# Full f32 products for a GEGLU layer and the q and k projections, in place of three products of rounded parts

### What does this kernel compute?

```python
# layer 0, its feed-forward part: hn is (1024, 128), geglu_w is (128, 1024)
hn = _layernorm(t, ln3_g, ln3_b)
gp = hn @ geglu_w + geglu_b
a, gate = (gp[..., :4 * c], gp[..., 4 * c:])
ff = a * jax.nn.gelu(gate, approximate=False) @ dense_w + dense_b
...
# layer 1, attention of 8 heads of 16 over 256 tokens, for each of 4 images
t = t + _L1_attn_ref(_ln_t(t), wq, wk, wv, wproj)
    q = heads(x @ wq.T)
    k = heads(x @ wk.T)
    v = heads(x @ wv.T)
    attn = jnp.einsum('bhnd,bhmd->bhnm', q, k) * SCALE
    attn = jax.nn.softmax(attn, axis=-1)
    out = jnp.einsum('bhnm,bhmd->bhnd', attn, v)
...
# then the experts, top 2 of 16
t = t + _L1_ffn_ref(_ln_t(t), gate_weight, w1, w2)
```

### Which lines change?

The GEGLU and the projections of queries and keys each become one product of the f32 tiles. All parting goes: 16 GpSimd operations on the weights, two ScalarE activations and two VectorE subtractions for `hn`, and the same for `z1`. TensorE waits for `hn` and `z1` themselves. Four tiles of 1024 f32 columns are no longer allocated.

```diff
@@ GpSimd
-            wqk = w_sb[:, WAT["wq"][0]:WAT["wk"][1]]
-            quarter = 2 * GE * P // 4
-            for w, high, low, parted in ((W("geglu"), geglu_h, geglu_l, geglu_parted),
-                                         (wqk, wqk_h[:, :], wqk_l[:, :], wqk_parted)):
-                for n in range(4):
-                    cols = slice(n * quarter, (n + 1) * quarter)
-                    nc.gpsimd.tensor_tensor(high[:, cols], w[:, cols], one_c[:, 0:1].to_broadcast([P, quarter]),
-                                            ALU.mult).then_inc(parted, 1)
-                    pool.wait_ge(parted, 2 * n + 1)
-                    nc.gpsimd.tensor_tensor(low[:, cols], w[:, cols], high[:, cols].bitcast(F32),
-                                            ALU.subtract).then_inc(parted, 1)
@@ ScalarE
-                nc.scalar.activation(half(hn_h, h), ps[:, 4 + h, :], ACT.Identity,
-                                     scale=V("ln3_g"), bias=V("ln3_b")).then_inc(hn_h_ready, 1)
                 ln_out(lns["ln3"], 4, hn, V("ln3_g"), V("ln3_b"), (h,))
...
                 act.wait_ge(lns["lna"]["turned"], 4 * (h + 1))
-                nc.scalar.activation(half(z1_h, h), ps[:, 4 + h, :], ACT.Identity).then_inc(z1_h_ready, 1)
                 ln_out(lns["lna"], 4, z1, halves=(h,))
@@ VectorE
-                if n < 2:
-
-                    dve.wait_ge(lns["ln3"]["out"], n + 1)
-                    nc.vector.tensor_tensor(half(hn_l, n), half(hn, n), half(hn_h, n).bitcast(F32),
-                                            ALU.subtract).then_inc(hn_l_ready, 1)
...
-            def z1_rest(h):
-
-                dve.wait_ge(lns["lna"]["out"], h + 1)
-                nc.vector.tensor_tensor(half(z1_l, h), half(z1, h), half(z1_h, h).bitcast(F32),
-                                        ALU.subtract).then_inc(z1_l_ready, 1)
...
-                if k == 0:
-                    z1_rest(1)
...
-            z1_rest(0)
@@ TensorE
-            pe.wait_ge(geglu_parted, 8)
-
             def geglu_step(n):
                 h, j = n // GE, n % GE
-                pe.wait_ge(hn_h_ready, h + 1)
+                pe.wait_ge(lns["ln3"]["out"], h + 1)
...
-                    nc.tensor.matmul(ps[:, bank, :], geglu_h[:, cols], half(hn_h, h), start=True, stop=False)
-                    nc.tensor.matmul(ps[:, bank, :], geglu_l[:, cols], half(hn_h, h), start=False, stop=False)
-                    pe.wait_ge(hn_l_ready, h + 1)
-                    nc.tensor.matmul(ps[:, bank, :], geglu_h[:, cols], half(hn_l, h), start=False, stop=True).then_inc(done, 1)
+                    nc.tensor.matmul(ps[:, bank, :], W("geglu")[:, cols], half(hn, h)).then_inc(done, 1)
...
-                pe.wait_ge(z1_l_ready, b // 2 + 1)
+                pe.wait_ge(lns["lna"]["out"], b // 2 + 1)
                 for j in range(2):
                     at_w = AH * HROWS * of_keys + (2 * g + j) * P
-                    for n, (w, z) in enumerate(((wqk_h, z1_h), (wqk_l, z1_h), (wqk_h, z1_l))):
-                        ins = nc.tensor.matmul(ps[:, 6 + of_keys, j * HW:(j + 1) * HW], w[:, at_w:at_w + P],
-                                               z[:, b * HW:(b + 1) * HW], start=(n == 0), stop=(n == 2))
+                    ins = nc.tensor.matmul(ps[:, 6 + of_keys, j * HW:(j + 1) * HW], wqk[:, at_w:at_w + P],
+                                           z1[:, b * HW:(b + 1) * HW])
                 ins.then_inc(qk_mm, 1)
...
-            pe.wait_ge(z1_h_ready, 1)
-            pe.wait_ge(wqk_parted, 8)
```

More of the change, by code:

```diff
@@ L221, in build @@
         with ExitStack() as rounded:
-            xm, wqk_h, wqk_l, z1_h, z1_l = (rounded.enter_context(nc.sbuf_tensor(name, [P, n * T], F32R)) for name, n in (
-                ("xm", 4), ("wqk_h", 1), ("wqk_l", 1), ("z1_h", 1), ("z1_l", 1)))
+            xm = rounded.enter_context(nc.sbuf_tensor("xm", [P, 4 * T], F32R))
         late = sb("late", [P, 8 * T])
@@ L227, in build @@
         keys = xm_l[:, :, :].rearrange("c s (n t) -> c s n t", n=PAIRS)
-        hn_h, hn_l = xm_h[:, 0, :], xm_l[:, 0, :]
-        geglu_h, geglu_l = xm_h[:, 1, :], xm_l[:, 1, :]
         ff_flat = wide[:, 0:GE * T]
@@ L316, in build @@
             "msda_mm msda_c_ready out_mm t1_ready t1_mm t1_c_ready")
-        geglu_parted, hn_h_ready, hn_l_ready, wqk_parted, z1_h_ready, z1_l_ready = sems(
-            "geglu_parted hn_h_ready hn_l_ready wqk_parted z1_h_ready z1_l_ready")
         gate_mm, lin_mm, gelu_ready, ff_ready, x1_mm, x1_ready = sems(
@@ L1451, in _ @@
                     turn(lns["lna"], 4, (0,))
+            wqk = w_sb[:, WAT["wq"][0]:WAT["wk"][1]]
             def project(u, of_keys):
```

### What does the profiler show before the change?

One profiled execution on the slowest core, in us unless ns is written; L12 is line 12 of the kernel. 1 busy time (PEld: TensorE's weight loads), 2 busy tenths in 40 slices (PEclk: granted clock), 3 DMA queues, 4 the chain that ended last, 5 costly groups with the idle time before them and its releaser, 6 DMA issues.

```text
span 276.5 us, 7256 instructions
## 1 busy us (share of the span) xinstructions
PE 222.3 (80%) x2920; PEld 155.0 (56%) x2920; DVE 207.0 (75%) x480; ACT 175.8 (64%) x257; POOL 48.1 (17%) x64
## 2 busy tenths in 40 slices
PE   0799539999999998769999777988987505999984
PEld 0489517766667666547888755665656402333352
DVE  5674887999999999964426877788858957888312
ACT  5347797999999997048524547767566392665610
POOL 7002937920000000010000200000000577200000
PEclk9999957999999999995999999999999855999999
DMA  6930000000000000590000000000000015495002
GB/s 141 369 129 2 0 0 4 2 5 2 2 2 5 2 2 2 195 393 22 2 0 1 2 0 2 0 2 0 0 4 4 28 49 171 141 370 232 2 2 76
DMA packets 8558, 16.38 MB, mean 59 GB/s; under 512 B 720, under 2 KB 5072, under 8 KB 8272
## 3 DMA queue, kind: packets, MB, share of 16 engines
q1 hardware_dynamic: 8016, 14.90, 15.4%
q0 software_dynamic: 512, 1.05, 1.2%
HBM read 12.80 MB, written 3.15 MB: 58 GB/s over the span
## 4 chain that ended last, share of the span: by engine, by line
PE 52%; issue 17%; DVE 15%; ACT 7%; DMA 4%; POOL 2%; SPq 1%; DVEq 1%; ACTq 0%; POOLq 0%
PE ps L1668 8%; PE ps L1366 5%; DVE wide L987 4%; DVE t_k L1033 3%; PE ps L1464 3%; PE ps L1432 3%; POOL slot_rows L510 2%; PE ps L1517 2%; PE ps L1691 2%; DVE msda L992 2%; DMA r_sb<-in_rows 2%; PE ps L1478 2%; PE ps L1422 2%; PE ps L1419 2%; PE ps L1490 2%
## 5 line engine op out<-in xcount | busy, mean ns | idle before, releaser
L595 ACT ACTIVATE arena<-ps,one_less_sq 128x1024 bf16<-128x1024 f32 x64 | 67.3, 1113 | 5.1 <-PE ps L1352 5.1
L1366 PEld LDWEIGHTS ps<-arena 128*128 128x128 bf16 x1536 | 43.6, 97 | 20.0 <-issue 10.6
L1366 PE MATMUL ps<-arena 128*128 128x48 bf16 x1536 | 49.8, 185 | 5.1 <-DVE wide L987 4.6
L992 DVE TENSOR_REDUCE msda<-wide 128x768 f32 x32 | 45.1, 1453 | 0.0
L1352 PE MATMUL ps<-wide,sel 64*128 64x512 bf16 x128 | 25.9, 403 | 7.3 <-ACT arena L595 7.3
L987 DVE TENSOR_TENSOR wide<-ps,wide 128x768 f32<-128x768 f32 x32 | 29.1, 950 | 1.6 <-PE ps L1366 1.6
L510 POOL DMA_INDIRECT slot_rows<-nrm,slots x16 | 16.1, 1006 | 66.2 <-ACT nrm L728 61.7
L1668 PE MATMUL ps<-arena,w_sb 128*32 x48 | 23.1, 626 | 0.0
L1033 DVE TENSOR_REDUCE t_k<-ps 128x2 f32<-128x512 f32 x32 | 20.5, 682 | 0.0
L664 ACT ACTIVATE wide<-ps 128x512 f32<-128x512 f32 x32 | 17.3, 594 | 1.4 <-PE ps L1502 1.3
L1676 PE MATMUL ps<-late,w_sb 128*32 128x512 f32 x80 | 16.2, 653 | 0.0
(11 more groups left out here) (318 smaller groups left out, 508.6 us busy)
## 6 DMA issues: line engine op xcount, KB each, us to landing
arena<-in_w_t SPq DMA_DIRECT2D x1, 4096.0 KB, 13.5
wide<-in_w_t SPq DMA_DIRECT2D x1, 4096.0 KB, 16.2
w_sb<-in_weights SPq DMA_DIRECT2D x1, 1544.0 KB, 8.6
slot_rows<-t_c SPq DMA_DIRECT2D x2, 768.0 KB, 10.2
late<-slot_rows SPq DMA_DIRECT2D x6, 256.0 KB, 3.8
x_sb<-in_x SPq DMA_DIRECT2D x4, 128.0 KB, 2.4
out<-xn SPq DMA_DIRECT2D x2, 256.0 KB, 2.2
r_sb<-in_rows SPq DMA_DIRECT2D x1, 288.0 KB, 5.2
```

The source lines that it names most:

```text
L595: nc.scalar.activation(hot[:, u, c:c + 5:4, :, :], ps[:, 2 * (c % 2):2 * (c % 2) + 2, :].rearrange("r p (b q) -> r p b q", b=B), ACT.Relu, ...
L992: nc.vector.tensor_reduce(msda[:, 4 * c + u:4 * c + u + 3:2, bass.ds(i, 1), :].rearrange("q b h d -> q b (h d)"), prod[:, c, :, :, :].rear ...
L1366: ins = nc.tensor.matmul(ps[:, 4 + b, p * NK * DH:(p + 1) * NK * DH], hot[:, u, p, b, :], rhs, start=(s == 0), stop=(s == PARTS - 1))
```

### How long did it take before?

| | before |
|---|---|
| median of 3 runs | 277.87 us |
| the profiled execution, its own time | 278.32 us |
| its span in the profile | 276.5 us |
| PE busy | 222.3 us (80%) |
| DVE busy | 207.0 us (75%) |
| ACT busy | 175.8 us (64%) |
| POOL busy | 48.1 us (17%) |
| chain that ended last | PE 52%, issue 17%, DVE 15%, ACT 7%, DMA 4% |

### What did the forecast say?

TensorE was taken as the limit where the change acts: 3.0 us for the GEGLU products, less 0.3, plus 1.6 for projections, less 0.5, gives +3.8 us, perhaps a little less; predicted 281.4 us, range 279.0 to 283.0.

### What happened to the run time?

The edit cost 1.3% of the run time.

| | before | after |
|---|---|---|
| median of 10 runs, one chip | 277.28 us (275.9 to 279.01) | 280.84 us (279.54 to 281.87) |
| ratio | | 1.0133, interval 1.01 to 1.0166 |
| the profiled execution, its own time | 278.32 us | 280.74 us |
| its span | 276.5 us | 278.8 us |
| PE busy | 222.3 us, 2920 records | 227.0 us, 2872 records |

The change costs 3.56 us (1.3%). GpSimd, VectorE and ScalarE all do less, TensorE does more, and its share of the chain that ended last goes from 52% to 54%.

A forecast was written before the change was run, and what follows sets the result against it.

The forecast's parts named there:

- The chain through the GEGLU is TensorE's: In the GEGLU, the chain is almost all TensorE products, with room left on Gelu and VectorE.
- A plain product costs 0.19 us more than the three that it replaces: In the GEGLU, 512 columns take 0.88 us plain against 0.69 us for three; 16 products add 3.0 us.
- The wait for the low half of the rows goes, -0.3 us: In the GEGLU, TensorE no longer waits for the rows' low half, which gives back 0.3 us.
- Each unit's chain holds one projection: In attention, plain projections cost 0.16 us more at some eight chain places, 0.3 us for the first two: 1.6 us.
- the activation that wrote the high part of `z1`: Ahead of the projections, this ScalarE activation lay on the chain; its removal gives back 0.5 us.
- The other projection of a unit is hidden: In attention, each unit's other projection runs beside the row maxima and adds nothing.
- The removed GpSimd work gives nothing: GpSimd's parting ends long before it is needed, and VectorE's sampling operations last the same without it: no gain.
- The clock as a rival: At the GEGLU's start, longer f32 products prolong half clock by over 1 us, loss above 2.8 us; no chance given.

### Why was the prediction right?

The forecast was 281.4 us, 3.5 us above the 277.87 us known then (its terms add up to 3.8 us, "perhaps a little less"), and 3.56 us was measured (280.84 against 277.28 us). **The main cause: in the GEGLU and in the projections TensorE sets the time, and one plain f32 product keeps it longer than the three products of rounded parts.** At full clock a product of 512 columns steps at 0.862 us (5.17 us for six), the three rounded ones together at 0.688 us (4.13 us for six). Sixteen of them make 2.8 us. In the trace the stretch from the first GEGLU product to the first projection grew by 2.50 us, and the attention part by 1.06 us. Together they make the whole of the median's difference; that it fits so closely is luck, since the two profiled spans differ by 2.3 us only, with 1.25 us of the difference made up for in stages that the changed products are no part of.

- **The chain through the GEGLU is TensorE's.** Right. After the change VectorE's eight multiplications there wait 17.5 us in all for their inputs, 13.1 us before, and TensorE doesn't wait between its products. With one of the three rounded products left out of the kernel before, the stretch lost 3.2 us of the 3.7 us that 16 products are worth (the whole time fell by 1.8 us), so TensorE is the limit at three products, and Gelu and VectorE are close behind at two.
- **A plain product costs 0.19 us more than the three that it replaces.** The mechanism was right, the size a little high: it was scaled up from a 128-column pair of records that took 0.22 us, to 0.88 us. Measured are 0.862 us and a difference of 0.174 us, so 2.8 us and not 3.0. How long a record takes fits that: each of the two records of a plain product of 512 columns takes 0.431 us at full clock, near two passes of 512 columns at 2.4 GHz (0.427 us), a rounded product 0.229 us, near one. The Trainium skill, in "FP8 and Floating Point Precision", section "TensorE Precision Notes", counts four passes for true f32; the trace agrees, with 2 x 0.431 us. So one plain product is worth 3.76 rounded ones, and it replaced three.
- **The wait for the low half of the rows goes, -0.3 us.** Right: 0.29 us of TensorE's chain at half clock, gone in the trace. 2.8 - 0.3 is the 2.5 us that the stretch grew by.
- **Each unit's chain holds one projection, +1.6 us in all at some eight places and the first two, and the activation that wrote the high part of `z1`, the rows that are projected, gives back 0.5.** Right to 0.1 us, with seven such places in place of eight. The first two projections together went from 1.43 to 1.73 us; of the two of the second unit one stayed hidden behind the row maxima and one cost 0.15 us; later ones went from 0.91 to 1.06 us. Writing z1 first in the kernel before took 0.47 us off the same part of the trace. With the projections alone made plain, the attention part grew by 1.07 us and the kernel took 278.14 us against 276.71 us.
- **The other projection of a unit is hidden.** Nearly: the period of a unit went from 5.93 to 6.12 us, 0.15 us for the one on the chain and 0.04 us because the scores now wait, just, for VectorE's part of the keys, which the other one feeds.
- **The removed GpSimd work gives nothing.** Right as far as the traces tell. VectorE's first operation in the sampling stage (the deformable attention, ahead of the GEGLU) that waits on TensorE waited 1.15 us with all the GpSimd parting in place and 1.27 us with none, but 1.74 us with all of it in another kernel: it goes with the moment at which TensorE's clock rises, not with GpSimd's work. With all the parting done and not used, the kernel took 282.11 us, above the kernel after by 1.3 us by the medians and 2.2 us by the ratios to the kernel before; its trace accounts for 0.7 us of that, for two ScalarE activations, and the rest stays open.
- **The clock as a rival.** In the GEGLU the half-clock stretch (records of 0.43 us for a rounded product of 512 columns instead of 0.23) lasts 6.8 us in both profiles, 123.8 to 130.6 us before and 122.7 to 129.6 us after. It costs about 2 us in either, so it is no part of the difference.

What stays open is why the change to the GEGLU alone costs more than in company. It took 283.8 us (278.72 to 284.83) and, in a second form with z1 written first, 281.73 us (280.29 to 283.28), 5 to 7 us above the kernel before where its own stretch of the trace is worth 2.5. One execution of the first form, with a mean granted clock of 0.938, did take 278.72 us, 2.0 us above the kernel before; but three of the second form, at 0.933, took 280.3 to 280.8 us. Each of the two traces, one of either form, shows TensorE at half clock once or twice more, in attention, at a cost of 2.6 and 6.2 us. All 12 executions of the kernel after have a mean granted clock of 0.932 to 0.939, as have (0.931 to 0.938) 18 of 20 and 12 of 18 executions of the kernel before that ran beside these; the four traces with a further stretch have 0.903 to 0.927. What starts them was not found. It was not TensorE's idle time of 1.84 us at its wait for `z1`: cut to 1.35 us, they came all the same, and in two of the four traces the clock had fallen before it. The sum of the parts therefore matches the whole in the traces, stage by stage, and not in the times.

### What carries over to other kernels?

Compare two ways of making a product by what a record of each takes in the stream at full clock, at the same width, not by the number of instructions: here 48 products of 0.23 us beat 32 records of 0.43 us. Less work on three engines buys nothing where the fourth is the limit; of all the parting removed, one activation of 0.5 us and one wait of 0.3 us were on the chain. And for a change of 1% look at the stage in the trace as well as the total: whole times moved by several microseconds with the stretches at half clock, while the stage differed only by the half clock within it (27.85 against 29.18 us for the same products), which its trace shows.

### What did the runs show of the hardware?

- In four of eight traces TensorE fell to half clock again in the filling of the attention pipeline, where it works in pieces with waits of 0.4 to 1.8 us: 31 us after it had risen in the GEGLU in three of them, 38 us in one. By the mean granted clock this comes and goes between executions of one kernel: the kernel before had 2 of 20 executions at 0.921 on one chip (281.3 and 281.7 us), and 5 of 18 at 0.920 or 0.921 on another (280.4 to 281.1 us); with the plain GEGLU alone, in its two forms, 7 of 11 were at 0.903 to 0.927. One such stretch lasted 10 us (164.9 to 175.1 us) and cost 2.6 us; for 3 us of it the chain was on ScalarE, whose operations last the same.
- A rounded product of 256 columns steps at 0.12 us (1.43 us for 12), not at half of the 0.229 us of 512 columns, while plain ones of 256 columns step at 0.216 us a record (1.73 us for 8), half of 0.431. The narrower the product, the less the three rounded ones had to win: 0.36 against 0.43 us at 256 columns, 0.69 against 0.86 us at 512.
